# The attention product of an audio tower on one Trainium2 core: float32 in one instruction, or float32r in three passes

## The chip, the core and the metric

The kernel runs on one core of a Trainium2 chip. The metric is the device time of one execution in microseconds. The core's engines each run a program of their own, in order, and wait for one another on semaphores: TensorE multiplies and transposes (operands in SBUF, results in PSUM), VectorE and ScalarE work on SBUF and PSUM, GpSimd on SBUF alone, and the queue of SyncE starts the transfers. The profile calls them PE (with PEld for the weight loads), DVE, ACT, POOL and SP.

## The reference

```python
h = tok(x)                                 # strided convolutions, gate, layer norm, SiLU: 32 batches x 375 tokens x 256
h = h + attn(layernorm(h), ...)
h = h + ffn(layernorm(h), ...)             # 4-bit weights, 16-bit activations, 256 -> 768 -> 256

def attn(x, ...):                          # no softmax: the product is linear in q, k and v
    q, k = l2norm(x @ Wq + bq), l2norm(x @ Wk + bk)      # 16 heads of 16
    v = x @ Wv + bv
    attn = (q @ k.T) / n ** sigmoid(m)     # per head
    return (attn @ v) @ Wo + bo
```

As there is no softmax, (q k') v is q (k' v). Per batch the kernel forms the matrix k' v of each head (scaled and masked to the heads' blocks, `head_m`), multiplies it by Wo, and so has one 256 by 256 matrix `m_wo`, the combined matrix. The attention of a batch is then the product of its normalised queries, 375 by 256, with `m_wo`.

## The kernel before

The program has three parts, one after the other: the convolutions (`conv_tower`), the attention (`attention`, with the quantisation of the feed-forward weights, `WeightQuantiser` and `ffn_weights`, between its steps), and the feed-forward network (`ffn_products`, `ffn_down`). The attention is a software pipeline written out by hand: each engine's function `run(s, par, has)` is called for step s = 0 to 35, and `has(k)` says that batch s - k exists, so a step works on up to five batches, each one stage further on. `par` is s % 2 and picks one of two buffers. The order of each engine's work is the order of the statements in its `run`; nothing is scheduled by a planner.

What a step in the middle (s = 10 to 31) issues around the change, by engine, with the lines:

- **TensorE**: transposes of the normalised rows of batch s (L999, into `XNT`); queries, keys and values of batch s - 1 (L1011, three passes of float32r parts); `head_m` times Wo of batch s - 3 into `MWO` (L1062); transposes of the second norm's rows of batch s - 4 (L999, `xn3`, into `XN3T`) and of the queries of batch s - 2 (L999, into `QT`); k' v of batch s - 2 (L1090); and the product of batch s - 3 into `ATT` (`product`, L1031).
- **ScalarE**: copies `XNT` out (L791); the second norm's rows of batch s - 4 (L805, waits for `shift_ready`); squares of queries and keys of batch s - 1 (L812); `combined`, which copies `MWO` to `m_wo` (L778); copies of `XN3T` (L825); the root for the l2 norm (L829); `queries`, which copies `QT` to `qT` (L784, two halves of 128 features); and `normalise`, the rows of batch s + 1 (L772).
- **VectorE**: the low part of `xnT` (L914); biases to queries, keys (L933) and values (L936, L949); the sums of squares per head (L944, L947); the mask on k' v (L956, waits for L1090); the reciprocal root by one Newton step (L962 to L968); a maximum for the feed-forward scale (L974); and `residual` of batch s - 3: attention plus input (L899, L901, wait for the product) and its mean and variance (L904, L908).
- **GpSimd**: the input plus the output bias (L851); the queries and keys of batch s - 1 times their inverse norms (L859, waits for L968); and from mean and variance to the second norm's scale and shift of batch s - 3 (L867, L868, L871, L873, wait for L908).

Where high and low parts are used (the convolutions, L1011, the feed-forward products), a float32 tensor is split into a float32r tensor, rounded, and the float32r rest: a copy gives the first, a subtraction the second, and three multiplications are summed in PSUM by the table `PASSES`, high by high, high by low, low by high. The product L1031 takes float32 operands instead:

```python
PASSES = ((0, 0), (0, 1), (1, 0))
...
mm = pe.matmul(dst, qT[:, mp, c, t * TOK:(t + 1) * TOK], m_wo[:, c],
               start=(c == 0), stop=(c == CH - 1))
```

In steps 4 to 9 VectorE's step ends with a piece of the quantiser (L215 to L230, for three matrices), and GpSimd's with one multiplication (L237). From step 33 on (s > B) there is no batch left to load: `combined`, `queries` and `residual` stand earlier in their steps, and step 34 has the transposes of the feed-forward weights between (L1138 on TensorE, L1145 on ScalarE, L1150 on VectorE).

Of the kernel before, what the change touches and what calls it, by code (L numbers as in the profile page):

```python
# [651 lines left out]
def attention(nc, ctx, dram, x_max, prep, quant, conv, near, work, bank, weights, x_rows, x_in, rstd_all, shift_all):  # L652
# [8 lines left out]
    def sem(name):  # L661
        used.append(ctx.enter_context(nc.semaphore(name)))
        return used[-1]
# [5 lines left out]
    def row_tile(name, shape):  # L669
# [5 lines left out]
    qT = work.cut("qT", [128, 2, CH, N])  # L675
    head_m = work.cut("head_m", [128, 2, CH, 128])
    m_wo = work.cut("m_wo", [128, CH, D])
# [19 lines left out]
    headm_done, headm_ready, mwo_done, mwo_ready = (  # L697
        sem(x) for x in ("headm_done", "headm_ready", "mwo_done", "mwo_ready"))
# [63 lines left out]
    def _(act):  # L762
# [12 lines left out]
        def combined(m):  # L775
            act.wait_ge(mwo_done, m + 1)
            wait(act, att_done, 2 * m)
            act.activation(m_wo[:].rearrange("p c d -> p (c d)"), MWO[:], ACT.Copy).then_inc(mwo_ready, 1)  # L778

        def queries(n, par):  # L780
            wait(act, att_done, 2 * (n - 1))
            for c in range(CH):
                act.wait_ge(qT_done, 2 * n + c + 1)
                act.activation(qT[:, par, c], QT[c][:, 0:N], ACT.Copy).then_inc(qT_ready, 1)  # L784
# [57 lines left out]
    def _(pool):  # L842
# [4 lines left out]
        def run(s, par, has):  # L847
# [13 lines left out]
            if s == 1:  # L861
                conv.inv_std(pool, 1, B - 1)
            if has(3):
                m, mp = s - 3, 1 - par
                pool.wait_ge(mv_ready, 3 * m + 3)
                wait(pool, shift_ready, m)
                pool.tensor_tensor(var_eps[:], mv[:, :, 1], eps[0:TOK], ALU.add).then_inc(veps_ready, 1)  # L867
                pool.tensor_scalar(neg_mean[:], mv[:, :, 0], -1.0, None, ALU.mult).then_inc(veps_ready, 1)  # L868
                pool.wait_ge(veps_ready, 2 * m + 2)
                wait(pool, xn3_ready, 3 * (m - 1))  # L870
                pool.tensor_tensor(rstd[:, mp], var_eps[:], neg_half[0:TOK], ALU.pow).then_inc(rstd_ready, 1)  # L871
                pool.wait_ge(rstd_ready, m + 1)
                pool.tensor_tensor(shift[:, mp], neg_mean[:], rstd[:, mp], ALU.mult).then_inc(shift_ready, 1)  # L873
# [13 lines left out]
    def _(dve):  # L887
# [5 lines left out]

        def residual(m, mp):
# [15 lines left out]
        def run(s, par, has):  # L910
# [5 lines left out]
            if s == B + 2:  # L916
                weights.vector(dve, 0)
            if s > B and has(3):
                residual(s - 3, 1 - par)
# [31 lines left out]

            if has(2):
                n = s - 2
                wait(dve, mwo_done, n - 1)
                dve.wait_ge(headm_done, n + 1)
                dve.tensor_tensor(head_m[:, par].rearrange("p c q -> p (c q)"), HEADM[:, 0:D],  # L956
                                  head_mask[:].rearrange("p c q -> p (c q)"), ALU.mult).then_inc(headm_ready, 1)
# [31 lines left out]
    def _(pe):  # L989
# [31 lines left out]
        def product(s, m, mp):  # L1021
            pe.wait_ge(mwo_ready, m + 1)
            pe.wait_ge(qT_ready, 2 * m + 2)
# [4 lines left out]
            for t in range(T):  # L1028
                dst = ATT[1][0:TOK, 0:D] if t == 2 else ATT[0][0:TOK, t * D:(t + 1) * D]
                for c in range(CH):  # L1030
                    mm = pe.matmul(dst, qT[:, mp, c, t * TOK:(t + 1) * TOK], m_wo[:, c],  # L1031
                                   start=(c == 0), stop=(c == CH - 1))
# [9 lines left out]
        def run(s, par, has):  # L1042
            if has(0):
                pe.wait_ge(xn_ready, T * s + T)
                wait(pe, qT_ready, 2 * (s - 2))
# [11 lines left out]
            if has(3):  # L1057
                m, mp = s - 3, 1 - par
                pe.wait_ge(headm_ready, m + 1)
                wait(pe, mwo_ready, m)  # L1060
# [5 lines left out]
            if s == B + 2:  # L1066
                pe.wait_ge(qT_ready, 2 * B)
# [6 lines left out]
            if has(2):  # L1074
                n = s - 2
                pe.wait_ge(qkn_ready, n + 1)
                if s > B:
                    pe.wait_ge(qT_ready, 2 * n)
                    pe.wait_ge(headm_ready, n)
# [655 lines left out]
def build(nc, a, out):  # L1735
    with ExitStack() as ctx:
# [25 lines left out]
        x_rows = rows_at.cut("x_rows", [128, ROWS_RING, CH, FT])  # L1762
        x_in = [ctx.enter_context(nc.semaphore(f"rows_in{i}")) for i in range(ROWS_RING)]
# [54 lines left out]
```

## Time and profile before

| | |
|---|---|
| three runs | 2216.24, 2219.1, 2220.06 us; median 2219.1 us |
| the profiled execution | 2220.98 us, of which 2219.2 us span from the first to the last instruction |
| mean granted TensorE clock | 0.987 of 2.4 GHz |
| TensorE busy | 2145.4 us (97% of the span) |
| VectorE, ScalarE, GpSimd busy | 1734.5 us (78%), 968.5 us (44%), 843.9 us (38%) |
| attention product L1031 | 192 multiplications as 384 records, 88.6 us busy |
| its stage | from about 960 to 1384 us |

A float32 multiplication leaves two records on PE, a float32r multiplication one. The end of a PE record is modelled, and records overlap: what a group costs is read from its start to the start of the next group. A row of the order of time merges neighbours of one line: it has the start, the time up to the last end, the engine and line, operation and operands, and the count; in brackets, how long the engine was idle before it and who released it.

### The profile page before, as it was taken

How to read it: one execution, taken by the hardware profiler on the slowest of the kernel's cores; microseconds unless marked ns; L12 is line 12 of the kernel's file. 1: busy time of each engine (PE TensorE's matmuls, PEld its weight loads, DVE VectorE, ACT ScalarE, POOL GpSimd, SP SyncE). 2: the span in 40 equal slices, each digit the busy share in tenths (PEclk: the TensorE clock that was granted, in tenths of full speed). 3: DMA queues.
4: the chain of work that ended last, by engine and by line, in shares of the span. 5: the costliest groups of instructions: out<-in, count | busy, mean ns of one | idle time of the engine just before them, and what ended most of it. 6: DMA issues, size and time to landing. Idle time of an engine off the chain costs nothing. (4 is left out here: it accounts for less than half of the span.)

```text
span 2219.2 us, 28935 instructions
## 1 busy us (share of the span) xinstructions
PE 2145.4 (97%) x10868; PEld 1797.3 (81%) x10868; DVE 1734.5 (78%) x2408; ACT 968.5 (44%) x1215; POOL 843.9 (38%) x901
## 2 busy tenths in 40 slices
PE   7999999999999999899999998999999989997999
PEld 4777777777777777778888887788878868877999
DVE  7766666666666666789888887687789999997776
ACT  3211111111111111254655664777489986655554
POOL 2433333333333333346444443222223333214554
PEclk9999999999999999999999999999999999998999
DMA  4111111111111111312223223577557778768883
GB/s 139 54 42 42 42 43 42 42 42 42 42 42 42 42 42 36 106 63 84 85 84 99 90 77 114 195 255 252 233 196 278 279 274 292 284 229 315 308 300 107
DMA packets 88942, 298.35 MB, mean 134 GB/s; under 512 B 10562, under 2 KB 50754, under 8 KB 77282
## 3 DMA queue, kind: packets, MB, share of 16 engines
q1 hardware_dynamic: 88384, 296.22, 38.4%
q8 instruction: 87, 1.43, 0.3%
q14 instruction: 53, 0.43, 0.1%
q10 hardware_dynamic: 418, 0.26, 0.1%
HBM read 159.74 MB, written 136.70 MB: 134 GB/s over the span
## 5 line engine op out<-in xcount | busy, mean ns | idle before, releaser
L592 PE MATMUL bank<-conv_w,s_part 128*125 128x512 f32 x3840 | 894.8, 395 | 5.3 <-DVE s_part L542 4.7
L592 PEld LDWEIGHTS bank<-conv_w,s_part 128*125 128x125 f32 x3840 | 711.9, 185 | 188.1 <-DVE s_part L542 6.0
L1572 PE MATMUL ffn_pair<-x_part,gu_w 128*128 128x500 f32 x2592 | 593.3, 391 | 19.3 <-DVE x_part L1449 8.8
L1572 PEld LDWEIGHTS ffn_pair<-x_part,gu_w 128*128 128x128 f32 x2592 | 487.8, 189 | 124.8 <-DVE x_part L1449 9.2
L445 POOL TENSOR_TENSOR stream<-x_raw 128x252 f32<-128x252 f32 x320 | 220.8, 724 | 388.3 <-DVE s_part L542 352.2
L1421 POOL TENSOR_TENSOR x_part<-x_full,x_part 128x1000 fp32r<-128x1000 f32 x68 | 174.9, 2572 | 390.8 <-ACT x_full L1349 369.9
L396 ACT ACTIVATE s_part<-stream 128x1260 fp32r<-128x1260 f32 x64 | 80.4, 1257 | 419.4 <-PE bank L592 399.8
L542 DVE TENSOR_TENSOR s_part<-stream,s_part 128x1260 fp32r<-128x1260 f32 x64 | 94.2, 1472 | 193.3 <-ACT s_part L396 193.3
L1730 PE MATMUL down_bank<-down_w,o_part 128*125 128x256 f32 x1728 | 205.5, 281 | 14.5 <-DVE o_part L1718 14.5
L1730 PEld LDWEIGHTS down_bank<-down_w,o_part 128*125 128x125 f32 x1728 | 205.3, 187 | 14.9 <-DVE o_part L1718 14.9
L1011 PE MATMUL bank<-qkv_w,xnT 128*125 128x256 f32 (+1 forms) x1152 | 212.2, 342 | 2.5 <-issue 2.5
L1011 PEld LDWEIGHTS bank<-qkv_w,xnT 128*125 128x125 f32 x1152 | 178.5, 187 | 30.8 <-issue 2.8
L859 POOL TENSOR_TENSOR qk<-qk,inv_norm 125x1536 f32<-125x1536 f32 x32 | 90.8, 2839 | 199.6 <-DVE inv_norm L968 199.6
L1677 POOL TENSOR_TENSOR res<-res,h_rows 125x256 f32<-125x256 f32 x96 | 105.0, 1096 | 107.7 <-ACT res L1702 91.5
L1494 DVE TENSOR_REDUCE g_min<-g 128x1 f32<-128x3000 f32 x24 | 78.7, 3278 | 48.0 <-ACT g L1356 48.0
L1369 ACT ACTIVATE ui<-ffn_pair,f_u 128x1000 int16<-128x1000 f32 x72 | 77.7, 1091 | 70.3 <-PE ffn_pair L1572 64.7
L1560 DVE TENSOR_TENSOR g<-gs_rows,ui 128x3000 f32<-128x3000 int16 x24 | 106.9, 4454 | 1.8 <-ACT ui L1369 1.8
L382 ACT ACTIVATE y<-y 125x768 f32<-125x768 f32 x32 | 27.1, 848 | 185.2 <-DVE y L518 185.2
L1718 DVE TENSOR_TENSOR o_part<-gi,o_part 128x1500 fp32r<-128x1500 int16 x48 | 101.6, 2116 | 1.6
L1356 ACT ACTIVATE g<-ffn_pair 128x1000 f32<-128x1000 f32 x72 | 72.2, 1003 | 61.1 <-PE ffn_pair L1572 61.1
L805 ACT ACTIVATE xn<-h,a_shift,a_rstd 125x256 f32<-125x256 f32 x96 | 50.8, 592 | 104.8 <-POOL a_shift L873 104.8
L1031 PE MATMUL bank<-m_wo,qT 128*125 128x256 f32 x384 | 88.6, 380 | 2.4 <-DVE v L949 1.7
(183 smaller groups left out, 2794.4 us busy)
## 6 DMA issues: line engine op xcount, KB each, us to landing
g_dram<-g SPq DMA_DIRECT2D x24, 1500.0 KB, 5.8
g<-g_dram SPq DMA_DIRECT2D x24, 1500.0 KB, 6.4
o_dram<-g SPq DMA_DIRECT2D x21, 1500.0 KB, 5.9
x_raw<-in_xT SPq DMA_DIRECT2D x128, 187.5 KB, 2.5
h_dram<-h SPq DMA_DIRECT2D x64, 336.0 KB
h_rows<-h_dram SPq DMA_DIRECT2D x64, 336.0 KB
gs_dram<-gs SPq DMA_DIRECT2D x24, 750.0 KB, 4.0
gs_rows<-gs_dram SPq DMA_DIRECT2D x24, 750.0 KB, 7.4
```

The costliest lines, as they stand in the source:

```text
L445: ins = pool.tensor_tensor(stream[:, :, f], x_raw[:, k % 2, :, p:p + 3 * SL - 2:3], x_raw[:, k % 2, :, q:q + 3 * SL - 2:3], op)
L542: dve.tensor_tensor(s_part[1][:, k % 2], stream[:], s_part[0][:, k % 2].bitcast(F32), ALU.subtract).then_inc(s_lo, 1)
L592: mm = pe.matmul(conv_bank(s, i)[0:TOK], s_part[a_][:, c, ph, POS[i], grp:grp + TOK], conv_w[b_][:, w, POS[i]], start=(first and j == 0), ...
L859: pool.tensor_tensor(rows, rows, inv_norm[:, np_, :, None].broadcast_to([TOK, NH3, HD]), ALU.mult).then_inc(qkn_ready, 1)
L1011: mm = pe.matmul(dst, xnT[a_][par][:, c, t * TOK:(t + 1) * TOK], qkv_w[b_][:, c, lo:hi], start=(c == 0 and i == 0), stop=(c == CH - 1 and ...
L1031: mm = pe.matmul(dst, qT[:, mp, c, t * TOK:(t + 1) * TOK], m_wo[:, c], start=(c == 0), stop=(c == CH - 1))
L1421: pool.tensor_tensor(x_part[1][:, m % SLOTS], x_full, x_part[0][:, m % SLOTS].bitcast(F32), ALU.subtract).then_inc(part_ready, 1)
L1560: dve.tensor_tensor(o[:, n % G_RING], gs_rows[:, n % G_RING], ui[:, n % 2], ALU.mult).then_inc(o_ready, 1)
L1572: mm = pe.matmul(dst, gu_w[a_][:, c, w0:w0 + 128], parts[b_][:, c], start=(c == 0 and i == 0), stop=(c == CH - 1 and i == 2))
L1677: pool.tensor_tensor(res[:, i % RES_RING, t], res[:, i % RES_RING, t], h2[:, i % H2_RING, t], ALU.add).then_inc(res_ready, 1)
L1718: dve.tensor_tensor(o_part[1][:, j % 2], oi[:, j % OI_RING], o_part[0][:, j % 2].bitcast(F32), ALU.subtract).then_inc(lo_ready, 1)
L1730: mm = pe.matmul(bank[k % NB][0:TOK, 0:D], o_part[a_][:, j % 2, c, e * TOK:(e + 1) * TOK], down_w[b_][:, c], start=(c == 0 and i == 0), st ...
```

## The change

The product of the attention takes three passes of float32r parts. ScalarE copies `QT` out twice, once as float32r (`qT[0]`, the high part) and once in full (`qT_full`); GpSimd subtracts the two into `qT[1]`, the low part. ScalarE copies `MWO` as float32r (`m_wo[0]`), and VectorE subtracts that from `MWO` into `m_wo[1]` (`combined_low`). TensorE's `product` waits for both low parts and issues 18 multiplications in place of six. Semaphores that counted two copies of the queries per batch count four.

```diff
@@ attention @@
-    qT = work.cut("qT", [128, 2, CH, N])
+    qT = [work.cut(f"qT{p}", [128, 2, CH, N], F32R) for p in range(2)]
+    qT_full = near.cut("qT_full", [128, CH, N])
...
-    m_wo = work.cut("m_wo", [128, CH, D])
+    m_wo = [work.cut("m_wo0", [128, CH, D], F32R), prep.m_wo_low]
...
@@ scalar @@
-            act.activation(m_wo[:].rearrange("p c d -> p (c d)"), MWO[:], ACT.Copy).then_inc(mwo_ready, 1)
+            act.activation(m_wo[0].rearrange("p c d -> p (c d)"), MWO[:], ACT.Copy).then_inc(mwo_ready, 1)
...
                 act.wait_ge(qT_done, 2 * n + c + 1)
-                act.activation(qT[:, par, c], QT[c][:, 0:N], ACT.Copy).then_inc(qT_ready, 1)
+                act.activation(qT[0][:, par, c], QT[c][:, 0:N], ACT.Copy).then_inc(qT_ready, 1)
+                wait(act, qT_low, n)
+                act.activation(qT_full[:, c], QT[c][:, 0:N], ACT.Copy).then_inc(qT_ready, 1)
@@ gpsimd, run, between L859 and L867 @@
+            if has(2):
+                n = s - 2
+                pool.wait_ge(qT_ready, 4 * n + 4)
+                wait(pool, att_done, 2 * (n - 1))
+                pool.tensor_tensor(qT[1][:, par], qT_full, qT[0][:, par].bitcast(F32), ALU.subtract).then_inc(qT_low, 1)
@@ vector @@
+        def combined_low(m):
+            dve.wait_ge(mwo_ready, m + 1)
+            wait(dve, att_done, 2 * m)
+            dve.tensor_tensor(m_wo[1].rearrange("p c d -> p (c d)"), MWO[:],
+                              m_wo[0].rearrange("p c d -> p (c d)").bitcast(F32), ALU.subtract).then_inc(mwo_low, 1)
...
             if s == B + 2:
+                dve.wait_ge(qT_low, B)
                 weights.vector(dve, 0)
             if s > B and has(3):
+                combined_low(s - 3)
                 residual(s - 3, 1 - par)
...
+            if s <= B and has(3):
+                combined_low(s - 3)
             if has(2):
                 n = s - 2
                 wait(dve, mwo_done, n - 1)
@@ tensor @@
         def product(s, m, mp):
-            pe.wait_ge(mwo_ready, m + 1)
-            pe.wait_ge(qT_ready, 2 * m + 2)
+            pe.wait_ge(mwo_low, m + 1)
+            pe.wait_ge(qT_low, m + 1)
...
                 for c in range(CH):
-                    mm = pe.matmul(dst, qT[:, mp, c, t * TOK:(t + 1) * TOK], m_wo[:, c],
-                                   start=(c == 0), stop=(c == CH - 1))
+                    for i, (a_, b_) in enumerate(PASSES):
+                        mm = pe.matmul(dst, qT[a_][:, mp, c, t * TOK:(t + 1) * TOK], m_wo[b_][:, c],
+                                       start=(c == 0 and i == 0), stop=(c == CH - 1 and i == 2))
...
-                wait(pe, mwo_ready, m)
+                wait(pe, mwo_low, m)
...
-                pe.wait_ge(qT_ready, 2 * B)
+                pe.wait_ge(qT_ready, 4 * B)
```

What that makes of the order of the engines, in a step in the middle. GpSimd before, from the output bias of one step to the scale and shift of the batch three steps back; the semaphores in brackets are what the instruction waits for:

```order
L851 TENSOR_TENSOR h_rows<-h_rows,bias_o 125x768 [waits xn_ready]
L859 TENSOR_TENSOR qk<-qk,inv_norm 125x1536 [waits inv_ready]
L867 TENSOR_TENSOR a_var_eps<-a_mv,a_eps 125x3 [waits shift_ready,a_mv_ready]
L868 TENSOR_SCALAR neg_mean<-a_mv 125x3
L871 TENSOR_TENSOR a_rstd<-a_var_eps,a_neg_half 125x3 [waits xn3_ready,a_veps_ready]
L873 TENSOR_TENSOR a_shift<-neg_mean,a_rstd 125x3 [waits a_rstd_ready]
```

GpSimd now (the same instructions have line numbers 3 to 8 higher in the changed file; `qT_114` is the low part, `qT_113` the high):

```order
L854 TENSOR_TENSOR h_rows<-h_rows,bias_o 125x768 [waits xn_ready]
L862 TENSOR_TENSOR qk<-qk,inv_norm 125x1536 [waits inv_ready]
L870 TENSOR_TENSOR qT_114<-qT_full,qT_113 128x750 [waits att_done,qT_ready]
L875 TENSOR_TENSOR a_var_eps<-a_mv,a_eps 125x3 [waits shift_ready,a_mv_ready]
L876 TENSOR_SCALAR neg_mean<-a_mv 125x3
L879 TENSOR_TENSOR a_rstd<-a_var_eps,a_neg_half 125x3 [waits xn3_ready,a_veps_ready]
L881 TENSOR_TENSOR a_shift<-neg_mean,a_rstd 125x3 [waits a_rstd_ready]
```

The subtraction L870 is new and stands between the queries' and keys' scaling and the second norm's four small instructions.

VectorE before, from the sums of squares to the first instruction of the residual:

```order
L944 TENSOR_REDUCE norm_109<-qk_sq 125x32 [waits sq_ready,inv_ready]
L944 TENSOR_REDUCE norm_109<-qk_sq 125x32 [waits sq_ready] x2
L947 TENSOR_SCALAR norm_109<-norm_109 125x96 [waits norm2_ready]
L949 TENSOR_TENSOR v<-bank,bias_qkv 125x256 [waits v_done]
L956 TENSOR_TENSOR head_m<-bank,head_mask 128x256 [waits headm_done,mwo_done]
L962 RECIPROCAL inv_norm<-nr 125x96 [waits root_ready]
```

VectorE now (`m_wo_87` is the low part, `m_wo_117` the high):

```order
L960 TENSOR_REDUCE norm_110<-qk_sq 125x32 [waits sq_ready,inv_ready]
L960 TENSOR_REDUCE norm_110<-qk_sq 125x32 [waits sq_ready] x2
L963 TENSOR_SCALAR norm_110<-norm_110 125x96 [waits norm2_ready]
L965 TENSOR_TENSOR v<-bank,bias_qkv 125x256 [waits v_done]
L905 TENSOR_TENSOR m_wo_87<-bank,m_wo_117 128x512 [waits att_done,mwo_ready]
L974 TENSOR_TENSOR head_m<-bank,head_mask 128x256 [waits headm_done,mwo_done]
L980 RECIPROCAL inv_norm<-nr 125x96 [waits root_ready]
```

The subtraction L905 is new, ahead of the mask on k' v; it waits for ScalarE's copy of `MWO`.

ScalarE now, from the root to the rows of the next batch (before, the two L787 were not there):

```order
L832 ACTIVATE nr<-norm_110 125x96 [waits norm2_ready]
L785 ACTIVATE qT_113<-bank 128x375 [waits qT_done,att_done]
L787 ACTIVATE qT_full<-bank 128x375 [waits qT_low]
L785 ACTIVATE qT_113<-bank 128x375 [waits qT_done]
L787 ACTIVATE qT_full<-bank 128x375 [waits qT_low]
L773 ACTIVATE xn<-h_rows,shift_all,rstd_all 125x256 [waits xnT_done,c_shift_ready,h_in2]
```

The copies in full alternate with the float32r copies, ahead of the rows that TensorE transposes next.

## Rows read from the trace of the kernel before

**Rows 1.** Table of stretches: length, busy time of each engine, PEclk, DMA share, GB/s
```profile
985.00:1325.00 340.00, 335.23 (x2083) 297.74 (x2082) 292.18 (x655) 195.49 (x429) 172.48 (x159) 0.99 0.27 88
```

**Rows 2.** Order of time, TensorE: first and last of 21 starts of L1062
```profile
1078.92 1.02 PE L1062 MATMUL bank<-wo,head_m 128*128 128x256 f32 x4
...
1339.66 1.02 PE L1062 MATMUL bank<-wo,head_m 128*128 128x256 f32 x4
```

**Rows 3.** Order of time, one step in mid-stage, all engines
```profile
1159.60 0.87 ACT L784 ACTIVATE qT<-bank 128x375 f32<-128x375 f32 x2
...
1160.33 1.60 ACT L772 ACTIVATE xn<-h_rows,shift_all,rstd_all 125x256 f32<-125x256 f32 x3
...
1160.63 2.76 PE L1031 MATMUL bank<-m_wo,qT 128*125 128x256 f32 x12
1160.90 0.42 DVE L956 TENSOR_TENSOR head_m<-bank,head_mask 128x256 f32<-128x256 f32 x1 [1.21 <-PE bank L1090]
1161.24 0.74 DVE L962 RECIPROCAL inv_norm<-nr 125x96 f32<-125x96 f32 x1
...
1162.94 2.82 POOL L859 TENSOR_TENSOR qk<-qk,inv_norm 125x1536 f32<-125x1536 f32 x1 [6.33 <-DVE inv_norm L968]
...
1163.22 0.81 PE L999 MATMUL bank<-ident,xn 125*128 125x125 f32 x6
...
1166.18 0.19 POOL L867 TENSOR_TENSOR a_var_eps<-a_mv,a_eps 125x3 f32<-125x3 f32 x1 [0.41 <-DVE a_mv L908]
...
1167.85 1.59 ACT L805 ACTIVATE xn<-h,a_shift,a_rstd 125x256 f32<-125x256 f32 x3 [3.19 <-POOL a_shift L873]
```

**Rows 4.** Costliest groups: form and count, then busy us and mean ns
```profile
L1730 PE MATMUL down_bank<-down_w,o_part 128*125 128x256 f32 x1728 | 205.5, 281 | 14.5 <-DVE o_part L1718 14.5
```

**Rows 5.** Instructions of line L1150: duration ns, least/median/most
```profile
L1150 DVE TENSOR_TENSOR down_w<-bank,down_w x3: 691/692/692, 1377.1 to 1378.9; 128x512 fp32r<-128x512 f32 x3
```

**Rows 6.** GpSimd: line L1421 (ns, least/median/most), and L445 among the costliest groups
```profile
L1421 POOL TENSOR_TENSOR x_part<-x_full,x_part x68: 2342/2361/4707, 1395.8 to 1973.4; 128x1000 fp32r<-128x1000 f32 x68
...
L445 POOL TENSOR_TENSOR stream<-x_raw 128x252 f32<-128x252 f32 x320 | 220.8, 724 | 388.3 <-DVE s_part L542 352.2
```

**Rows 7.** Order of time, two steps in which VectorE waited for ScalarE's L812
```profile
1053.28 1.87 DVE L944 TENSOR_REDUCE norm<-qk_sq 125x32 f32<-125x512 f32 x3 [0.27 <-ACT qk_sq L812]
...
1056.01 0.74 DVE L962 RECIPROCAL inv_norm<-nr 125x96 f32<-125x96 f32 x1
...
1350.36 1.59 ACT L805 ACTIVATE xn<-h,a_shift,a_rstd 125x256 f32<-125x256 f32 x3 [7.38 <-POOL a_shift L873]
...
1351.86 1.66 ACT L812 ACTIVATE qk_sq<-qk 125x512 f32<-125x512 f32 x3
...
1352.57 1.87 DVE L944 TENSOR_REDUCE norm<-qk_sq 125x32 f32<-125x512 f32 x3 [0.33 <-ACT qk_sq L812]
```

**Rows 8.** Order of time, VectorE and GpSimd, in steps with the quantiser
```profile
1017.75 3.06 DVE L230 TENSOR_SCALAR w_gate_q<-w_gate_raw 128x1536 int16<-128x1536 f32 x1
...
1032.75 1.73 DVE L224 TENSOR_TENSOR w_gate_raw<-w_gate_q,w_gate_scale 128x1536 f32<-128x1536 int16 x1
...
1034.39 0.96 DVE L230 TENSOR_SCALAR w_up_q<-w_up_raw 128x1536 int16<-128x1536 f32 x1
...
1032.92 1.61 POOL L867 TENSOR_TENSOR a_var_eps<-a_mv,a_eps 125x3 f32<-125x3 f32 x1 [0.42 <-DVE a_mv L908]
```

**Rows 9.** Order of time, the first full step and the last ones
```profile
960.08 0.83 PE L999 MATMUL bank<-ident,xn 125*128 125x125 f32 x6 [2.10 <-ACT qT L784]
...
1359.85 2.85 PE L1031 MATMUL bank<-m_wo,qT 128*125 128x256 f32 x12 [0.69 <-ACT m_wo L778]
...
1360.69 0.31 DVE L908 BATCH_NORM_AGGREGATE a_mv<-a_stats 125x2 f32<-125x6 f32 x3
```

**Rows 10.** Order of time, TensorE after a long wait and after a short one
```profile
1023.06 1.36 PE L999 MATMUL bank<-ident,xn 125*128 125x125 f32 x6 [2.38 <-DVE qk L933]
...
1041.75 2.83 PE L1031 MATMUL bank<-m_wo,qT 128*125 128x256 f32 x12 [0.56 <-DVE v L949]
```

More of the change, by code:

```diff
@@ L696, in attention @@
     qkn_ready, qT_done, qT_ready = sem("qkn_ready"), sem("qT_done"), sem("qT_ready")
-    headm_done, headm_ready, mwo_done, mwo_ready = (
-        sem(x) for x in ("headm_done", "headm_ready", "mwo_done", "mwo_ready"))
+    headm_done, headm_ready, mwo_done, mwo_ready, mwo_low, qT_low = (
+        sem(x) for x in ("headm_done", "headm_ready", "mwo_done", "mwo_ready", "mwo_low", "qT_low"))
     att_done, h2_ready, stats_ready, mv_ready = (sem(x) for x in ("att_done", "h2_ready", "a_stats_ready", "a_mv_ready"))
@@ L1044, in run @@
                 pe.wait_ge(xn_ready, T * s + T)
-                wait(pe, qT_ready, 2 * (s - 2))
+                wait(pe, qT_ready, 4 * (s - 2))
                 if not has(3):
@@ L1077, in run @@
                 if s > B:
-                    pe.wait_ge(qT_ready, 2 * n)
+                    pe.wait_ge(qT_ready, 4 * n)
                     pe.wait_ge(headm_ready, n)
@@ L1762, in build @@
         x_rows = rows_at.cut("x_rows", [128, ROWS_RING, CH, FT])
+        prep.m_wo_low = rows_at.cut("m_wo1", [128, CH, D], F32R)
         x_in = [ctx.enter_context(nc.semaphore(f"rows_in{i}")) for i in range(ROWS_RING)]
```

## The prediction

> **What bounds the kernel now.** I read the table of stretches first, then TensorE's order of time, one batch in full, and the few steps that differ. The change touches only the attention stage. There TensorE is busy 335.23 of 340.00 us [rows 1], so every microsecond taken from its work should count, as long as nothing else becomes longer than it. The stage repeats: from the first to the last of 21 starts of the L1062 pair lie 260.74 us, so 20 steps of 13.04 us, one per batch [rows 2]. What the reader is to see in the one step [rows 3]: VectorE waits 1.21 us for TensorE before L956; GpSimd waits 6.33 us before L859, because VectorE's reciprocal chain (L962 to L968) can only start after L956. All the other engines follow TensorE, with slack. Whether the change pays is decided by how much slack, and on which path.
>
> **What it takes from TensorE.** The product L1031 of a batch is six float32 multiplications of two records each. It starts at 1160.63, and the work behind it, the six transposes L999, at 1163.22 [rows 3]: 2.59 us. In their place stand 18 float32r multiplications of the same 125 by 256 shape. L1730 has that form: 205.5 us for 1728, 0.119 us each [rows 4], so 18 take 2.14 us. Gain 0.45 us a step: TensorE alone would need 13.04 - 0.45 = 12.59 us.
>
> **What it adds to ScalarE.** Two more copies of 128x375 a step. The two L784 of today hold the queue from 1159.60 to the start of L772 at 1160.33 [rows 3], 0.73 us; so +0.73 us ahead of L772. L772 ends at 1161.93 and its readers, the transposes, start at 1163.22: about 1.2 us of slack pays for it, less the 0.45 us that the product gives back. By itself it costs about nothing; its cover is that slack, and if L805 ahead of it comes late, it is gone.
>
> **What it adds to VectorE.** One subtraction of 128x512 out of PSUM into float32r: 0.69 us [rows 5], 0.67 from start to start. It stands between L949 and L956. While VectorE waits 1.21 us there, it is hidden; TensorE's product now waits for it too. If VectorE comes later, it is on the path at its full price.
>
> **What it adds to GpSimd, and why I put the weight here.** One subtraction of 128x750, placed behind L859 and ahead of L867. Today L867 starts 0.41 us after L859 ends [rows 3]. The price: the same operation with the same types (two float32 inputs in SBUF, float32r out) is L1421, 2.361 us for 1000 elements [rows 6], so 1.77 us for 750, with some fixed part 1.80. Bounds: at L859's rate (2.82 us for 1536, one operand repeated, [rows 3]) 1.38; at L445's rate (724 ns for 252 strided elements, [rows 6]) 2.15. I take 1.80, since L1421 is the nearest in form.
>
> GpSimd has idle time, but this is not the place of it. Behind L867 to L873 waits ScalarE's L805, behind that L812, behind that VectorE's L944, and L944 leads back to L962 and L859 of the next step. That is a loop of one step, and its length is a lower bound of the step:
> - L962 start to L859 start: 1161.24 to 1162.94, 1.70 [rows 3]
> - L859: 2.82; the new subtraction: 1.80, less 0.08 for two starts without a gap
> - L867 start to L805 start: 1166.18 to 1167.85, 1.67 [rows 3]
> - L805 start to L812 start to L944 start: 1350.36, 1351.86, 1352.57, a step in which L944 did wait for L812: 2.21 [rows 7]
> - L944 start to L962 start with no wait between: 1053.28 to 1056.01, 2.73 [rows 7]
> - the subtraction on VectorE, now between these two: 0.67
>
> Sum 13.52 us. Without the two new terms it is 11.1 us, so it had 1.9 us of slack under 13.04 and nothing showed it. Now it is longer than TensorE's 12.59 and than the 13.04 of today: the step becomes 13.52, and TensorE waits some 0.9 us a step, most of it ahead of the product, for the subtraction on VectorE. L956 no longer waits for TensorE.
>
> The Trainium skill (GPSIMD Engine Reference, Performance versus the Vector engine) speaks against the placement: it gives 4497 ns for a GpSimd tensor_tensor of 2048 elements against 2293 on VectorE, and calls VectorE the place for elementwise work. Its figure would make the new subtraction an estimated 1.65 us and the sum below some 3 us smaller; L1421's 2.361 us for 1000 is dearer than it (2.20), and the measurement decides.
>
> **The sum.** From step 10 to step 31 there are 21 steady steps: 21 x 0.48 = **+10.1**.
>
> Steps 3 to 9 carry the quantiser of the weights in six of them. Steps 3 and 4 take the loop's surplus, +0.5 and +0.6. In step 5 VectorE is the bound: it pays 0.67 and gets back a 0.4 us wait for the product, +0.2. In step 6 L230 took 3.06 us beside GpSimd's L237, and 0.96 us in the next step [rows 8]; L237 now comes 1.8 us later, behind L230, so -2.0. In steps 7 to 9 VectorE's L224 ran 1.73 us from 1032.75, and GpSimd's L867, started at 1032.92, took 1.61 us in place of 0.19, up to L224's end [rows 8]: these two exclude each other. The new subtraction will start before L224 and hold it for 1.5 us, and L867 again ends only after L224: +1.8 for each of three steps. Together **+4.7**, bounded by -1 (nothing in steps 7 to 9) and +9 (no gain in step 6, 2.5 each in the three).
>
> The Trainium skill (SBUF — State Buffer, Who interferes with whom) has this as a lock: a VectorE operation with two inputs in SBUF and a GpSimd operation that reads SBUF exclude each other for the whole instruction, and the first to start holds it. The 1.61 us agree. By shared bandwidth in its place the three steps would cost about 0.5 each and the sum would be 4 us smaller.
>
> At the start TensorE waited 2.10 us at 960.08 for an L784 copy [rows 9]; it now waits for all four, **+0.7**. At the end, in the last two products, the low part stands on VectorE behind the residual of the batch before. That residual's last instruction, L908, ends at 1361.00 today; pushed back by the same loop in the step before (1.80 less the 0.41 that L867 waited, 1.4) it ends at 1362.4, and with 0.7 for the subtraction the product starts at 1363.1 in place of 1359.85 [rows 9], less 0.45 for its own length: 2.8. The last product stands behind four subtractions of the weights and, I estimate, loses another price of one, 0.7. Together **+3.5**, bounds +2 and +5.
>
> 10.1 + 4.7 + 0.7 + 3.5 = **+19.0 us**. The profiled execution took 2220.98 us, 1.9 over the median of 2219.1; so 2240.0 for it and **2238.1** on the median's scale. Later stages keep their work.
>
> **Rivals.**
> - TensorE stays the bound and all low parts hide: 32 x 0.45 = -14.4, 2204.7. For it: TensorE's 98.6% share of the stage. Against it: the loop must be under 12.59, so the GpSimd subtraction under 0.87 us, over a third below even the lower bound. This is the other side. 8%.
> - The GpSimd subtraction is near its lower bound of 1.38: loop 13.10, the steady steps +1.3, and with the other terms at their lower ends +3 in all: 2222, which is no change that a measurement of this kernel can tell (0.2%, 4.4 us). 7%.
> - TensorE's waits lower its granted clock. After a wait of 2.38 us, at 1023.06, six transposes took 1.36 us [rows 10], in place of 0.81 [rows 3]; after one of 0.56 us the product took 2.83, little more than its 2.76. The waits that I expect are of the second kind. If each step paid like the first, the 2.95 us of the product and the transposes would take 1.36/0.81 as long, +2.0, of which 0.9 fills the waits: 27 x 1.1 = 30 us more, 2268. 5%.
>
> **How the numbers follow.** Forecast 80%, slower. Its bounds: the loop at 13.10 with the cheap ends, 0.7 - 1 + 1.3 + 2 = +3; at 13.87 (2.15 us) 0.7 + 9 + 17.4 + 5 = +32. All ends at once are unlikely, so the range is 2222 to 2249. It takes in the second rival and leaves out the first and the third, 13%, and the far end of the sum. Slower 85%, same 7%, faster 8%.
>
> **What would show it.** Right: steps of about 13.5 us between L1062 pairs in mid-stage; GpSimd's subtraction at 1.8 us and L867 starting right behind it; L805 waiting for L873 some 1.5 us longer; L944 waiting for L812 in each step and no wait before L956; TensorE waiting at the product for VectorE. Wrong: steps of 12.6 us with TensorE busy throughout; or L956 still waiting for TensorE, which means that the loop closes elsewhere than I put it.

## The result, and the profile after

The changed kernel takes 2232.69 us (median of 4 runs, 2230.63 to 2233.43), the kernel before 2218.39 us (4 runs): 1.0063 times as long, 95% interval [1.0046, 1.0081]. That is 14.3 us slower; +19.0 was forecast. The two profiled executions are 11.8 us apart by their spans (2231.0 and 2219.2).

TensorE has less to do and waits more: table of stretches after, columns as in [rows 1].

```profile
985.00:1325.00 340.00, 324.83 (x2197) 290.74 (x2196) 301.56 (x663) 209.79 (x472) 206.89 (x178) 1.00 0.27 86
```

TensorE fell from 335.23 to 324.83 us, at a full granted clock. The order of time of TensorE gives the step, as [rows 2] did, here for its pair of multiplications in steps 11 and 30:

```profile
1081.56 1.03 PE L1081 MATMUL bank<-wo,head_m 128*128 128x256 f32 x4
...
1335.27 1.03 PE L1081 MATMUL bank<-wo,head_m 128*128 128x256 f32 x4
```

Nineteen steps in 253.71 us, 13.35 each (13.04 before), by turns some 13.1 and 13.6. The table of waits for 985 to 1325 us of the changed kernel says who waits for whom (total us, times, longest):

```profile
POOL qk L862 <- DVE inv_norm L986: 130.6, 25, 5.6
ACT xn L808 <- POOL a_shift L881: 111.4, 25, 6.5
...
PEld bank L1050 <- DVE m_wo L905: 16.1, 24, 1.4
DVE norm L960 <- ACT qk_sq L815: 14.7, 22, 1.0
...
PE bank L1050 <- DVE m_wo L905: 10.5, 15, 1.2
```

The same table of the kernel before:

```profile
ACT xn L805 <- POOL a_shift L873: 88.2, 26, 5.3
...
DVE head_m L956 <- PE bank L1090: 24.2, 20, 1.2
...
DVE norm L944 <- ACT qk_sq L812: 1.0, 3, 0.4
```

VectorE's waits for TensorE (head_m, 24.2 us) are gone from the list; its waits for ScalarE's squares grew from 1.0 to 14.7 us, and TensorE now waits for VectorE's low part (PEld, the weight loads, in 24 steps; the multiplications in 15). One step of the changed kernel, in order of time, shows the loop closed:

```profile
1154.20 2.82 POOL L862 TENSOR_TENSOR qk<-qk,inv_norm 125x1536 f32<-125x1536 f32 x1 [5.56 <-DVE inv_norm L986]
...
1156.97 1.83 POOL L870 TENSOR_TENSOR qT<-qT_full,qT 128x750 fp32r<-128x750 f32 x1
...
1158.74 0.21 POOL L875 TENSOR_TENSOR a_var_eps<-a_mv,a_eps 125x3 f32<-125x3 f32 x1
...
1160.44 1.59 ACT L808 ACTIVATE xn<-h,a_shift,a_rstd 125x256 f32<-125x256 f32 x3 [4.44 <-POOL a_shift L881]
...
1161.93 1.65 ACT L815 ACTIVATE qk_sq<-qk 125x512 f32<-125x512 f32 x3
...
1162.65 1.87 DVE L960 TENSOR_REDUCE norm<-qk_sq 125x32 f32<-125x512 f32 x3 [0.95 <-ACT qk_sq L815]
...
1165.01 0.68 DVE L905 TENSOR_TENSOR m_wo<-bank,m_wo 128x512 fp32r<-128x512 f32 x1
...
1165.61 0.42 DVE L974 TENSOR_TENSOR head_m<-bank,head_mask 128x256 f32<-128x256 f32 x1
...
1165.75 2.39 PE L1050 MATMUL bank<-m_wo,qT 128*125 128x256 f32 x18 [0.59 <-DVE m_wo L905]
1165.94 0.74 DVE L980 RECIPROCAL inv_norm<-nr 125x96 f32<-125x96 f32 x1
...
1170.42 1.51 POOL L870 TENSOR_TENSOR qT<-qT_full,qT 128x750 fp32r<-128x750 f32 x1
```

From L862 each row releases the next, to L980, which releases the next L862 1.70 us later; against [rows 3], L974 (L956 before) stands here without a wait: it starts 0.60 us behind L905. The subtraction takes 1.83 us in this step and 1.51 in the next.

### The profile page after: what moved, and what is told of

It is laid out like the page before. It is cut to its first block and busy times, and to the rows that moved or that the text cites. A ratio compares the mean times of both kernels' runs of the same rounds, so it can differ in the third digit from the quotient of the medians.

```text
span 2231.0 us, 29509 instructions
## 1 busy us (share of the span) xinstructions
PE 2143.6 (96%) x11060; PEld 1800.1 (81%) x11060; DVE 1752.9 (79%) x2440; ACT 991.2 (44%) x1279; POOL 892.5 (40%) x933
## 5 line engine op out<-in xcount | busy, mean ns | idle before, releaser
L445 POOL TENSOR_TENSOR stream<-x_raw 128x252 f32<-128x252 f32 x320 | 220.8, 723 | 388.5 <-DVE s_part L542 352.8
L1749 PEld LDWEIGHTS down_bank<-down_w,o_part 128*125 128x125 f32 x1728 | 205.1, 187 | 14.9 <-DVE o_part L1737 14.9
L862 POOL TENSOR_TENSOR qk<-qk,inv_norm 125x1536 f32<-125x1536 f32 x32 | 90.8, 2838 | 176.1 <-DVE inv_norm L986 176.1
L808 ACT ACTIVATE xn<-h,a_shift,a_rstd 125x256 f32<-125x256 f32 x96 | 50.8, 592 | 134.9 <-POOL a_shift L881 134.9
L1050 PE MATMUL bank<-m_wo,qT 128*125 128x256 f32 x576 | 78.3, 291 | 19.0 <-DVE m_wo L905 14.4
```

The source lines that it names most:

```text
L445: ins = pool.tensor_tensor(stream[:, :, f], x_raw[:, k % 2, :, p:p + 3 * SL - 2:3], x_raw[:, k % 2, :, q:q + 3 * SL - 2:3], op)
L862: pool.tensor_tensor(rows, rows, inv_norm[:, np_, :, None].broadcast_to([TOK, NH3, HD]), ALU.mult).then_inc(qkn_ready, 1)
L1749: mm = pe.matmul(bank[k % NB][0:TOK, 0:D], o_part[a_][:, j % 2, c, e * TOK:(e + 1) * TOK], down_w[b_][:, c], start=(c == 0 and i == 0), st ...
```

## The experiments

"Before" in the ratios is the kernel before, run on the same chips. The mean step is taken from step 11 or 12 to step 30, by the same pair of multiplications.

| run | median us | ratio to before [95%] | mean step us |
|---|---|---|---|
| changed kernel | 2232.69 | 1.0063 [1.0046, 1.0081] | 13.35 |
| e1_behind | 2221.01 | 1.0015 [1.0006, 1.0024] | 12.69 |
| e2_ahead | 2246.56 | 1.0134 [1.0119, 1.0150] | 13.56 |
| e3_twice | 2284.38 | 1.0300 [1.0281, 1.0319] | 14.92 |
| e4_aligned | 2238.64 | 1.0095 [1.0080, 1.0111] | 13.43 |
| e5_offset | 2229.38 | 1.0055 [1.0041, 1.0069] | 13.20 |
| e6_both | 2213.90 | 0.9982 [0.9973, 0.9991] | 12.69 |
| e7_no_matrix_low | 2227.50 | 1.0049 [1.0033, 1.0064] | 13.35 |
| e8_low_beside | 2225.98 | 1.0034 [1.0021, 1.0047] | 13.35 |
| e9_rows_first | 2233.98 | 1.0069 [1.0053, 1.0084] | 13.38 |
| e10_no_low_rows | 2227.30 | 1.0038 [1.0024, 1.0051] | 13.38 |
| e11_beside_rows | 2226.67 | 1.0032 [1.0021, 1.0043] | 13.38 |
| e12_both_rows | 2215.91 | 0.9987 [0.9978, 0.9996] | 12.73 |

**e1_behind: GpSimd's subtraction out of the loop.**

```diff
@@ gpsimd, run, between L862 and L875 @@
-            if has(2):
...
-                pool.tensor_tensor(qT[1][:, par], qT_full, qT[0][:, par].bitcast(F32), ALU.subtract).then_inc(qT_low, 1)
@@ gpsimd, run, behind L881 @@
+            if has(2):
...
+                pool.tensor_tensor(qT[1][:, par], qT_full, qT[0][:, par].bitcast(F32), ALU.subtract).then_inc(qT_low, 1)
```

Expected: 

> GpSimd's subtraction is moved behind L881 of its step, so that the second norm's scale and shift no longer wait for it; nothing else changes. Loop theory (the loop over GpSimd sets the step): the loop loses the 1.51 or 1.83 us of the subtraction and becomes shorter than TensorE's own 12.6 us, so mid-stage steps become even, 12.6 to 12.7 us in place of 13.1 and 13.6 by turns; 21 steps give -14 us, the steps with the quantiser some more, the last two products give 1 or 2 us back since the low part comes later there: 2213 us, between 2208 and 2218. Rival (the wait of TensorE's product for VectorE's low part of the matrix, wherever GpSimd works): steps stay at 13.3 us and the time within 2 us of 2232.7.

The steps did as the loop theory has it, 12.69 us, and VectorE waits for TensorE again:

```profile
DVE head_m L974 <- PE bank L1109: 9.7, 20, 0.6
```

The time, 2221.01, missed the expectation by 8 us, and the loss is outside the steady steps. In order of time, TensorE at the start and the end of the stage:

```profile
960.48 1.48 PE L1017 MATMUL bank<-ident,xn 125*128 125x125 f32 x6 [2.85 <-ACT qT_full L787]
961.62 8.73 PE L1029 MATMUL bank<-qkv_w,xnT 128*125 128x512 f32 x36
...
1359.54 3.61 PE L1050 MATMUL bank<-m_wo,qT 128*125 128x256 f32 x18 [5.33 <-POOL qT L881]
...
1394.60 15.59 PE L1591 MATMUL ffn_pair<-x_part,gu_w 128*128 128x500 f32 x57 [8.64 <-DVE x_part L1468]
```

The product of step 33 waits 5.33 us for the later low part, and behind both waits the same work runs slower: 8.73 us for 36 multiplications that take 6.55 in mid-stage, 3.61 for a product that takes 2.39. The table of stretches (columns as in [rows 1]) shows a granted clock of 0.50, the lower of TensorE's two levels (1.2 GHz), at both places:

```profile
959.70:966.40 6.70, 5.92 (x17) 4.92 (x18) 2.71 (x7) 2.24 (x5) 5.59 (x3) 0.50 0.00 0
...
1359.00:1362.30 3.30, 2.76 (x13) 2.79 (x14) 0.00 (x0) 0.33 (x1) 0.44 (x1) 0.50 0.02 5
```

Of the loss at the start 2.1 us are not the edit's: up to there both kernels issue the same instructions, and in the changed kernel, behind the same wait of 2.85 us, the clock stayed at 1.00 and the 36 took 6.55 us. The wait of 5.33 us is the edit's. The first feed-forward multiplication starts at 1394.60, before at 1390.97.

**e2_ahead: the subtraction ahead of the scaling of queries and keys**, where GpSimd waits some 5 us anyway.

```diff
@@ gpsimd, run, ahead of L862 @@
+            if has(2):
...
+                pool.tensor_tensor(qT[1][:, par], qT_full, qT[0][:, par].bitcast(F32), ALU.subtract).then_inc(qT_low, 1)
@@ gpsimd, run, behind L862 @@
-            if has(2):
...
-                pool.tensor_tensor(qT[1][:, par], qT_full, qT[0][:, par].bitcast(F32), ALU.subtract).then_inc(qT_low, 1)
```

Expected: 

> GpSimd's subtraction is moved ahead of L862, into the 5.4 us in which GpSimd waits for VectorE's reciprocal chain. Loop theory: it ends about when that chain ends, so nothing is delayed: steps of 12.6 to 12.7 us as with the place behind the shift, and in the last steps the low part is early, which spares the 3.2 us wait of the product at 1372: 2210 us, between 2204 and 2216. Rival (VectorE's low part of the matrix holds the product, wherever GpSimd works): within 2 us of 2232.7.

A miss: slower than the changed kernel, 13.56 us a step. In order of time, GpSimd (L862 is the subtraction here, L867 the scaling) and VectorE:

```profile
1162.02 1.80 POOL L862 TENSOR_TENSOR qT<-qT_full,qT 128x750 fp32r<-128x750 f32 x1 [4.43 <-ACT qT_full L787]
1162.09 1.85 DVE L982 TENSOR_TENSOR nr<-inv_norm 125x96 f32<-125x96 f32 x1
1163.97 0.26 DVE L984 SCALAR_TENSOR_TENSOR nr<-nr,norm 125x96 f32<-125x96 f32 x1
1164.60 2.82 POOL L867 TENSOR_TENSOR qk<-qk,inv_norm 125x1536 f32<-125x1536 f32 x1 [0.78 <-DVE inv_norm L986]
```

The wait for ScalarE's copy ends just ahead of VectorE's Newton step, whose L982 takes 0.26 us elsewhere and here 1.85, up to 0.12 us behind the subtraction's end; in the next step 1.56 beside a subtraction of 1.52. VectorE is held for GpSimd's whole instruction, so the subtraction is in the loop all the same, and with it ScalarE's four copies, which it waits for. The rule that the prediction took from the Trainium skill (SBUF — State Buffer, Who interferes with whom) agrees: L982 has two inputs in SBUF.

**e3_twice: the subtraction twice**, the first time into a spare buffer.

```diff
+                pool.tensor_tensor(qT_spare, qT_full, qT[0][:, par].bitcast(F32), ALU.subtract)
                 pool.tensor_tensor(qT[1][:, par], qT_full, qT[0][:, par].bitcast(F32), ALU.subtract).then_inc(qT_low, 1)
```

Expected: 

> GpSimd does its subtraction twice, the first time into a spare buffer. Loop theory: every step between the third and the last grows by the length of one subtraction, 1.5 to 1.8 us, 28 of them: +46 us, 2279, between 2270 and 2290; L960 waits for L815 by that much longer. Rival (GpSimd has idle time, 5.4 us before L862, that takes it up): less than +8 us.

As expected: steps of 14.58 and 15.27 us by turns, 1.57 more on the mean than in the changed kernel. There is no slack left; a further subtraction costs nearly its own duration.

**e4_aligned and e5_offset: why 1.51 and 1.83.** The two buffers of the high part lie 3000 bytes apart in the changed kernel. e4 makes four tiles, each on a multiple of 32 bytes; e5 keeps that and moves the full copy by 8 bytes.

```diff
-    qT = [work.cut(f"qT{p}", [128, 2, CH, N], F32R) for p in range(2)]
+    qT = [[work.cut(f"qT{p}_{i}", [128, CH, N], F32R) for i in range(2)] for p in range(2)]
@@ e5 alone @@
-    qT_full = near.cut("qT_full", [128, CH, N])
+    qT_full = near.cut("qT_full", [128, CH * N + 2])[:, 2:].rearrange("p (c n) -> p c n", c=CH)
```

Expected: 

> The two buffers of each part of the queries become tiles of their own that start at a multiple of 32 bytes, in place of the second starting 3000 bytes behind the first. In the changed kernel the subtraction takes 1.51 us for the first buffer and 1.83 for the second, by turns. If the start's alignment is the reason, both take 1.51 us, all mid-stage steps become 13.1 us, and the time falls by 27 x 0.24 = 6 us, to 2226 or 2227. If it is something else (the distance between the operands, what VectorE does meanwhile), the two lengths stay apart and the time stays within 2 us of 2232.7.

Expected: 

> Layout as in the run with four separate tiles, but the full copy of the queries starts 8 bytes later, so that for both buffers its distance to the high part is, modulo 32 bytes, that of the buffer that took 1.51 us. If that distance sets the time of GpSimd's subtraction: 1.51 us for both buffers, steps of 13.1 us throughout, 21 x 0.33 less than the run with four tiles (2238.6), about 2229 to 2232. If the start of the high and low parts themselves sets it (both on a multiple of 32 bytes here): 1.8 us for both, steps of 13.4, 2238.6 again.

The instructions of the subtraction (least, median, most, ns) in the changed kernel:

```profile
L870 POOL TENSOR_TENSOR qT<-qT_full,qT x32: 1509/1644/1832, 964.2 to 1378.3; 128x750 fp32r<-128x750 f32 x32
```

in e4:

```profile
L870 POOL TENSOR_TENSOR qT<-qT_full,qT x32: 1766/1812/1826, 964.5 to 1383.4; 128x750 fp32r<-128x750 f32 x32
```

and in e5:

```profile
L870 POOL TENSOR_TENSOR qT<-qT_full,qT x32: 1514/1517/1527, 963.7 to 1375.4; 128x750 fp32r<-128x750 f32 x32
```

e4 went the other way than hoped: aligned, both buffers are slow. (Its expectation has the two the wrong way round: in the changed kernel the first buffer, the aligned one, takes 1.83 us.) In e5 both are fast. In the slow cases the full copy and the high part start at the same offset modulo 32 bytes, in the fast ones 8 apart. The parts' own starts are ruled out, since e4 and e5 share them; and e8 (below), where the full copy has two buffers too, 3000 bytes apart like those of the high part, takes 1.77 to 1.82 us for both. Eight bytes are worth 0.3 us an instruction and some 9 us of the kernel.

**e7_no_matrix_low: VectorE's subtraction out of the loop.** Left out of the computation: the low part of the matrix and the multiplications that read it.

```diff
+TWO_PASSES = ((0, 0), (1, 0))
...
-                combined_low(s - 3)
...
-            pe.wait_ge(mwo_low, m + 1)
+            pe.wait_ge(mwo_ready, m + 1)
...
-                    for i, (a_, b_) in enumerate(PASSES):
+                    for i, (a_, b_) in enumerate(TWO_PASSES):
```

Expected: 

> VectorE's low part of the matrix and the multiplications that read it are left out (high and low queries times the high part of the matrix: two passes of three). If VectorE's 0.67 us stands in the loop as the prediction has it, steps fall by just that, from 13.35 to about 12.7 us (12.4 and 12.9 by turns), and the time to about 2214 to 2218. If the loop is closed elsewhere, by GpSimd's own work or by TensorE's, steps stay at 13.3 or fall by the 0.7 us that the third pass takes on TensorE; TensorE alone would then need 11.9, so 12.4 and 12.9 by turns with VectorE no longer waiting for TensorE is what tells the loop from TensorE.

A miss: still 13.35 us a step, now by turns 12.6 and 14.1, so VectorE's 0.67 us alone is not what holds it. In order of time, over two steps:

```profile
1151.26 0.74 DVE L972 RECIPROCAL inv_norm<-nr 125x96 f32<-125x96 f32 x1
...
1155.73 1.82 POOL L871 TENSOR_TENSOR qT<-qT_full,qT 128x750 fp32r<-128x750 f32 x1
...
1163.32 0.21 DVE L957 TENSOR_SCALAR norm<-norm 125x96 f32<-125x96 f32 x1
...
1165.20 1.59 ACT L774 ACTIVATE xn<-h_rows,shift_all,rstd_all 125x256 f32<-125x256 f32 x3
...
1166.85 0.86 PE L1009 MATMUL bank<-ident,xn 125*128 125x125 f32 x6 [1.20 <-ACT xn L774]
...
1177.62 0.42 DVE L966 TENSOR_TENSOR head_m<-bank,head_mask 128x256 f32<-128x256 f32 x1 [1.20 <-PE bank L1101]
1177.96 0.74 DVE L972 RECIPROCAL inv_norm<-nr 125x96 f32<-125x96 f32 x1
```

This is a second loop, over two steps: from VectorE's reciprocal through GpSimd's subtraction and ScalarE's squares to the norms, 12.06 us; the root, the four copies of the queries and the rows on ScalarE up to TensorE's transposes, 3.53; from there through queries, keys, values and k' v on TensorE back to the reciprocal, 11.11. Together 26.70 us, 13.35 a step, and the turns measured make 14.12 + 12.58 = 26.70. It holds GpSimd's subtraction once and all four copies, and not VectorE's subtraction.

**e8_low_beside: GpSimd's and ScalarE's part beside the old product.** TensorE's product is the float32 one of before, from `qT_full`; the low part is computed and read by nobody.

```diff
+                act.activation(qT_full[:, par, c], QT[c][:, 0:N], ACT.Copy).then_inc(qT_ready, 1)
...
+                pool.tensor_tensor(qT[1][:, par], qT_full[:, par], qT[0][:, par].bitcast(F32), ALU.subtract).then_inc(qT_low, 1)
...
-                    mm = pe.matmul(dst, qT[:, mp, c, t * TOK:(t + 1) * TOK], m_wo[:, c],
+                    mm = pe.matmul(dst, qT_full[:, mp, c, t * TOK:(t + 1) * TOK], m_wo[:, c],
```

Expected: 

> The kernel before with its float32 product and no subtraction on VectorE; only the two extra copies on ScalarE and the subtraction on GpSimd are added, and the low part is read by nobody. The loop theory: 13.35 less VectorE's 0.67 is 12.7 us, under the 13.04 that TensorE's float32 product sets, so the steps stay at 13.04 and the time within 3 us of the kernel before, start and quantiser steps aside. Rival, that GpSimd's subtraction costs by itself, by contention or by delaying ScalarE's rows: steps above 13.04 by some part of 1.6 us, +5 us or more.

The rival held, 7.6 us slower than before at 13.35 us a step: the second loop again (12.05, 3.54 and 11.11 us from the reciprocal at 1153.51), with neither the new passes nor VectorE's subtraction in the kernel. What the new passes gave back on TensorE plays no part in the loss.

**e9, e10, e11: the rows ahead of the queries' copies.** To take the copies out of the second loop, ScalarE's rows (L773) were put ahead of them, in the changed kernel (e9), in e7 (e10) and in e8 (e11).

```diff
+            if 3 <= s and s + 1 < B:
+                normalise(s + 1)
             if s <= B and has(2):
                 queries(s - 2, par)
-            if 3 <= s and s + 1 < B:
-                normalise(s + 1)
```

Expected: 

> The changed kernel; only ScalarE's rows of the next batch stand ahead of the four copies of the queries. Two loops are now in question: the prediction's, over GpSimd's subtraction and VectorE's (13.35 us as the steps measure), which holds no copy of the queries; and a second one, over two steps, GpSimd's subtraction, ScalarE's root, the four copies, the rows, TensorE and back to VectorE (26.7 us for two steps in the run without the low part of the matrix). If the first bounds the changed kernel: steps stay at 13.35, time 2231 to 2234. If the second: steps fall by 0.7 to about 12.6, 2216 to 2219.

Expected: 

> The run without the low part of the matrix, and its rows of the next batch ahead of the queries' copies. If the second loop (root, copies, rows, TensorE) held it at 13.33 us a step, the four copies' 1.45 us leave the loop of two steps, and the first loop without VectorE's 0.67 us is next: 12.7 us a step, 21 x 0.6 less than its 2227.5, so 2213 to 2217. If not the copies but GpSimd's work itself costs: 13.3 again, 2227.

Expected: 

> The kernel before with the copies and GpSimd's subtraction beside its float32 product, and its rows of the next batch ahead of the queries' copies. By the second loop the steps fall from 13.33 us to TensorE's 13.04 (the first loop is 12.7 here): 21 x 0.3 less than 2226, so 2218 to 2221. If GpSimd's subtraction costs by contention or by its place alone: 13.3 again, 2226.

Nothing moved, and the edit turned out not to do what it was for. In e10 the same transposes now wait for the copies:

```profile
1194.84 0.83 PE L1009 MATMUL bank<-ident,xn 125*128 125x125 f32 x6 [1.28 <-ACT qT_full L788]
```

`XNT` and `QT` are the same PSUM banks, so the transposes need the rows and the copies, in whichever order ScalarE does them. e10 and e11 missed for that reason, and e9, which came out at the number expected of the first loop, tells nothing between the two; the rows of the changed kernel do, in the next section. A kernel with `XNT` and `QT` in banks of their own was not tried. In the changed kernel it could win little: the product ahead of the transposes waits for VectorE's low part and leaves them only some 0.1 us (2.34 us from its start to theirs in every step, 2.2 where nothing holds them in e1 and e6).

**e6_both and e12_both_rows: candidates.** e6 is e5 with the subtraction behind L881 in steps 4 to 31 and in its changed place in steps 2, 3, 32 and 33 (the expectation numbers the last ones wrongly), and `combined_low` ahead of the weights' subtractions in step 34. e12 is e6 with the rows first.

```diff
@@ gpsimd, run, between L862 and L875 @@
-            if has(2):
+            if (s < 4 or s >= B) and has(2):
@@ gpsimd, run, behind L881 @@
+            if 4 <= s < B and has(2):
...
+                pool.tensor_tensor(qT[1][par], qT_full, qT[0][par].bitcast(F32), ALU.subtract).then_inc(qT_low, 1)
@@ vector, run @@
+            if s > B and has(3):
+                combined_low(s - 3)
             if s == B + 2:
                 dve.wait_ge(qT_low, B)
                 weights.vector(dve, 0)
             if s > B and has(3):
-                combined_low(s - 3)
```

Expected: 

> A candidate: the subtraction behind the shift chain in steps 4 to 33, in its changed place ahead of it in steps 2, 3, 34 and 35; the shifted full copy of the run with the offset; in steps 34 and 35 VectorE's low part of the matrix stands ahead of the weights' four subtractions. The loop theory: steps of 12.6 to 12.7 us in mid-stage as in the run with the subtraction behind, the 2 us lost at the start and some of the 8 us lost at the end come back: about 2215 (2210 to 2219), at or a little below the kernel before. Rival: the end depends on the last matrix alone and not on the place of the low parts, then 2220 again.

Expected: 

> The candidate with the subtraction behind the shift chain (2213.9), and its rows of the next batch ahead of the queries' copies. In mid-stage TensorE bounds it at 12.65 us, so nothing changes there; in the steps with the quantiser, where TensorE waits for these rows, some 1 to 4 us may come back: 2210 to 2214. If the copies, now later, are waited for: up to 2217.

e6 is 4.5 us faster than the kernel before and 19 faster than the changed one: 0.9982 [0.9973, 0.9991], a gain, but one of 0.2%, the size that the prediction took for no change. Its first feed-forward multiplication starts at 1386.97, 4.0 us ahead of before. e12 gives no more (2215.91, 0.9987). In e6 TensorE's stage reads as before, busy nearly throughout, with shorter steps:

```profile
985.00:1325.00 340.00, 333.38 (x2297) 302.21 (x2296) 311.36 (x693) 221.82 (x499) 211.60 (x185) 1.00 0.27 88
```

Of the 19 x 0.35 = 6.7 us that the steady steps win, part goes at the end, where one wait stays, again with a granted clock of 0.50 behind it (1356.7 to 1360.0 us):

```profile
1356.16 3.79 PE L1056 MATMUL bank<-m_wo,qT 128*125 128x256 f32 x18 [3.02 <-POOL qT L870]
```

## Why the prediction was right, step by step

**TensorE's own gain: right.** With the subtraction off the critical path the steps are 12.69 us (e1, e6); 12.59 was worked out for TensorE alone. The gain is 0.35 us a step where 0.45 was taken: from the product's start to the transposes behind it lie 2.2 to 2.34 us there, not 2.14.

**The loop: right in place; one term too large, one neighbour missed.** Most signs named came: L875 right behind L870, L808 waiting 4.44 us in place of 3.19, L960 waiting for L815 (22 times in some 25 steps; "each step" was a little too much), TensorE waiting for L905. L974 is without a wait only in every second step, as shown below. e1 and e3 show that GpSimd's subtraction bounds the step: taken off the path it gives 0.66 us a step back, doubled it costs 1.57. The mis-sized term is its price: 1.80 us was taken from L1421, and one buffer takes 1.51. With the mean of both, 1.67, the sum 13.52 becomes 13.39; 13.35 was measured. The Trainium skill's figure (GPSIMD Engine Reference, Performance versus the Vector engine), from which the prediction estimated 1.65 us, lies near that mean, but it gives one price where the trace has two.

What the prediction did not see is the second loop. It said of ScalarE's copies that their cover is gone if L805 comes late, and stopped there; worked out, that chain is as long as the first, 13.35 us a step. So VectorE's 0.67 us was counted as a part of the loss, and leaving it out wins no time in the steps (e7). In the changed kernel the same three stretches as in e7, from the reciprocal at 1152.50, are again 12.06, 3.53 and 11.11 us, and in every second step it is TensorE's k' v that releases L974:

```profile
1163.66 1.51 PE L1109 MATMUL bank<-qk,v 125*128 125x128 f32 x12
...
1177.25 1.51 PE L1109 MATMUL bank<-qk,v 125*128 125x128 f32 x12
...
1178.14 0.68 DVE L905 TENSOR_TENSOR m_wo<-bank,m_wo 128x512 fp32r<-128x512 f32 x1
...
1178.86 0.42 DVE L974 TENSOR_TENSOR head_m<-bank,head_mask 128x256 f32<-128x256 f32 x1
```

L974 starts 0.72 us behind L905 here and 0.60 in the step before. It is 0.1 us behind the end of k' v here (1177.25 + 1.51 = 1178.76), as it is wherever it waits for TensorE, and 0.44 in the step before. So the second loop is the longer of the two in the changed kernel, by some 0.12 us in 26.70. That is the sign that the prediction named for a loop that closes elsewhere, too short to appear in the table of waits. e4 and e5 separate the two loops. With both subtractions slow (e4, 13.43 us), L974 follows L905 by 0.60 us in each step and k' v by 0.26 or more: the first loop. With both fast (e5, 13.20 us), it follows k' v by 0.11 to 0.15 us in each step: the second. The forecast of the step was so near in part by luck: the loop that was summed, with VectorE's 0.67 us, comes out almost as long as the one that was missed.

**Where the 14.9 us up to the feed-forward network came from.** By the starts of the reciprocal (L980) in steps 3, 10 and 31 and of the first feed-forward multiplication, after against before:

| stretch | forecast | measured |
|---|---|---|
| start, to step 3 | +0.7 | +1.1 |
| steps 3 to 9 | +4.7 | +1.8 |
| steps 10 to 30 | +10.1 | +6.2 |
| step 31 to the feed-forward network | +3.5 | +5.9 |
| sum | +19.0 | +14.9 |

The feed-forward network itself was 3.1 us shorter in this profiled execution than in the one before; its work is the same, and the medians are 14.3 apart. Why is not shown; the granted clock stood at 0.50 longer in it before (from 1808.3 to 1818.5 us, against 1823.2 to 1830.0 after).

**The quantiser: mechanisms right, sizes off.** In order of time in the changed kernel:

```profile
1019.16 0.90 DVE L230 TENSOR_SCALAR w_gate_q<-w_gate_raw 128x1536 int16<-128x1536 f32 x1
...
1031.04 1.51 POOL L870 TENSOR_TENSOR qT<-qT_full,qT 128x750 fp32r<-128x750 f32 x1
1031.33 2.83 DVE L224 TENSOR_TENSOR w_gate_raw<-w_gate_q,w_gate_scale 128x1536 f32<-128x1536 int16 x1
1032.51 1.70 POOL L875 TENSOR_TENSOR a_var_eps<-a_mv,a_eps 125x3 f32<-125x3 f32 x1
```

L230 fell from the 3.06 us of [rows 8] to 0.90, and the step won 3.2 us where 2.0 were taken. Part of that can be the granted clock: before, it was 0.50 from 1023.2 to 1026.6 us, behind the wait of [rows 10]; in the changed kernel it stayed at 1.00. L224 is held by the subtraction, 2.83 us in place of 1.73, and holds L875 in turn for 1.70, as worked out; but with the subtraction at 1.51 or 1.83 and L224 beginning behind its start, the three steps lost 1.7, 1.5 and 1.0 us, not 1.8 each.

**The end: a different wait.** The prediction put the low part of the matrix behind VectorE's residual. In order of time, the last three products of the changed kernel:

```profile
1365.74 2.42 PE L1050 MATMUL bank<-m_wo,qT 128*125 128x256 f32 x18 [0.83 <-DVE m_wo L905]
1372.27 3.87 PE L1050 MATMUL bank<-m_wo,qT 128*125 128x256 f32 x18 [3.25 <-POOL qT L870]
1384.31 2.40 PE L1050 MATMUL bank<-m_wo,qT 128*125 128x256 f32 x18 [1.77 <-DVE m_wo L905]
```

The last but one waits for GpSimd's low part of the queries, 3.25 us, and then takes 3.87 us in place of 2.39, at the lower granted clock:

```profile
1372.70:1376.00 3.30, 3.30 (x18) 3.30 (x17) 0.00 (x0) 1.58 (x3) 0.99 (x2) 0.50 0.03 8
```

That is the third rival (a long wait, then slower work), in one place and not in every step: in mid-stage, with waits of 0.6 us, the granted clock stayed at 1.00.

**The rivals.** TensorE as the bound: e1 shows that it needs the subtraction elsewhere. A subtraction at 1.38 us: the fast layout of e5 comes within 0.14 us of that, at 13.20 us a step, and is still 1.0055 of before: the second loop holds its steps, and the stretch from step 31 on loses as in the changed kernel.

## What to carry to other kernels

Before adding work to an engine with idle time, follow what waits behind that place round to the same instruction of the next step, along every branch, also over two steps, and sum it: a step can be bound by a loop in which no single engine is busy throughout. If one term of a loop is taken away and the time stays, look for a second loop of the same length before doubting the first. The same work just behind the instructions that others wait for cost no time that the steady steps show (e1).

## What was not expected of the hardware

- GpSimd's subtraction of 750 float32 elements a partition takes 1.51 or 1.81 us by where its two inputs start: 1.81 with both at the same offset modulo 32 bytes, 1.51 with 8 bytes between them. Other distances were not tried.
- A VectorE instruction of 0.26 us took 1.85 when it met a GpSimd instruction of 1.80 us that had begun 0.07 us ahead of it (e2): idle time on one engine is a gift only if the other doesn't need SBUF for two inputs just then.
- After single waits of 2.85 to 5.33 us TensorE's next work took 1.3 to 1.6 times as long (8.73 for 6.55 us, 3.61 and 3.87 for 2.39), each time at a granted clock of 0.50. The length of the wait alone did not decide it. In the changed kernel the clock stayed at 1.00 behind a wait of 2.85 us (6.55 us for the 36 multiplications) and behind one of 1.77 (2.40 for the last product); in e1 the last product too waited 1.77 us, and took 3.69 at 0.50.
